# The expert stage of a routed feed-forward kernel: unrolled loop, experts in registers, one row load for each tile

### What does this kernel compute?

```python
x = x + tanh(g_xattn[0]) * xattn(layernorm(x), ctx_1024, ctx_1024, fside, Wq, Wk, Wv, Wo)
x = x + tanh(g_ffn[0]) * ffn(layernorm(x), wr, br, w1, b1, w2, b2)

def ffn(x, wr, br, w1, b1, w2, b2):          # w1 (8, 256, 1024), w2 (8, 1024, 256)
    expert_id = argmax(x @ wr + br, axis=-1)
    h = einsum("bsh,ehf->ebsf", x, w1) + b1[:, None, None, :]
    h = gelu(h, approximate=False)
    y = einsum("ebsf,efh->ebsh", h, w2) + b2[:, None, None, :]
    return einsum("ebsh,bse->bsh", y, one_hot(expert_id, 8))
```

### What was edited?

The expert stage's loop is gone: all 28 steps are unrolled. The experts of eight tiles are packed in one number (three numbers in all) that TensorE, ScalarE and VectorE each read once into registers and take apart there. The transposes of tile s stand in step s between the last chunks instead of at the head of step s+1; steps 0 and 1 have them at the head. Each row tile is loaded once, four tiles ahead, into a ring of eight, and is kept until its output. The gated bias is added to the rows in step s+1, so that the output takes two operations instead of three, and those now stand at the head of VectorE's step. The last tile's hidden values are split by VectorE in two halves, and its second layer waits for each half alone. Weight pieces 7 and 8 are asked for by ScalarE. In each chunk, first and second layer and the order of wide and narrow matmuls stay.

```diff
+        DIGITS = 8
+        QP = -(-NT // DIGITS)
+        assert NE ** DIGITS <= 2 ** 24
+        epad = sb("epad", [P, QP, DIGITS], F32)
+        epow = sb("epow", [P, QP, DIGITS], F32)
         qtab = sb("qtab", [P, QP], I32)
+        qsum = sb("qsum", [P, QP], F32)
...
-        ra = sbi("ra", [P, 2, RW], F32)
-        rb = sbi("rb", [P, 2, RW], F32)
+        rr = sbi("rr", [P, RING, RW], F32)
         xnf = sbi("xnf", [P, 2, D], F32)
         fxh = sbi("fxh", [P, 2, DK, P], F16)
         fxl = sbi("fxl", [P, 2, DK, P], F16)
         hid = sbi("hid", [P, 2, FC, P], F32)
         hh = sbi("hh", [P, 2, FC, P], F16)
         hl = sbi("hl", [P, 2, FC, P], F16)
-        yb = sbi("yb", [P, D], F32)
-        yt = sbi("yt", [P, D], F32)
-        yo = sbi("yo", [P, 2, D], F32)
+        yo = sbi("yo", [P, OUTS, D], F32)
...
-        def fsteps(eng, body):
-            for s in range(FPEEL):
-                body(s, s % GROUP)
-            with eng.Fori(FPEEL // GROUP, NT // GROUP) as q:
-                for r in range(GROUP):
-                    body(GROUP * q + r, r)
-            for s in range(NT - NT % GROUP, NT + FLAG):
-                body(s, s % GROUP)
+        def fsteps(body):
+            for s in range(NT + FLAG):
+                body(s, s % 2)
 
         PAD_SPLIT = (3, 5)
         FIRST = 4
 
         def fhas(s, lag):
-            return not isinstance(s, int) or 0 <= s - lag < NT
+            return 0 <= s - lag < NT
+
+        def experts(eng):
+            regs = [eng.value_load(qtab[0:1, q:q + 1], min_val=0, max_val=NE ** DIGITS - 1) for q in range(QP)]
+            return lambda t: regs[t // DIGITS] // NE ** (t % DIGITS) % NE
...
-        def load_piece(p):
+        def load_piece(p, queue=None):
+            queue = queue or nc.sync
             if p >= 2:
-                nc.sync.wait_ge(w_hi, p - 1)
-                nc.sync.wait_ge(w_lo, p - 1)
+                queue.wait_ge(w_hi, p - 1)
+                queue.wait_ge(w_lo, p - 1)
...
-            def load_rows(t, buf, sems):
-                r = sp.value_load(rtab[0:1, bass.ds(t, 1)], min_val=0, max_val=NE * CAP)
-                if isinstance(t, int) and t == 0:
-                    sp.wait_ge(padded, 16 * (PAD_SPLIT[1] + 1))
-                    sp.wait_ge(pool_padded, 16 * (NE - PAD_SPLIT[1]))
-                    for i in range(ROWS):
-                        sp.wait_ge(row_free[i], 16 * (T // ROWS))
-                sp.dma_start(buf, rowbuf[bass.ds(r, P), :]).then_inc(sems, 16)
-            for t in range(FIRST):
-                wait(sp, f_xn, t - 1)
-                load_rows(t, ra[:, t % 2, :], ld_ra[t % 2])
-                if t in (1, 2):
-                    load_piece(EARLY + t - 1)
-
-            def fbody(s, quad):
-                par = quad % 2
-                if not isinstance(s, int) or FIRST <= s + 1 < NT:
-                    wait(sp, f_xn, s)
-                    load_rows(s + 1, ra[:, 1 - par, :], ld_ra[1 - par])
-                if fhas(s, 4):
-                    t = s - 4
-                    wait(sp, f_yo, t - 1)
-                    wait(sp, f_id, t - 1)
-                    load_rows(t, rb[:, par, :], ld_rb[par])
-                if isinstance(s, int) and s - 1 in AT_FSTEP and AT_FSTEP[s - 1] + 2 < NP:
+            for i in range(ROWS):
+                sp.wait_ge(row_free[i], 16 * (T // ROWS))
+            sp.wait_ge(padded, 16 * (PAD_SPLIT[1] + 1))
+            sp.wait_ge(pool_padded, 16 * (NE - PAD_SPLIT[1]))
+
+            def load_rows(t):
+                r = sp.value_load(rtab[0:1, t:t + 1], min_val=0, max_val=NE * CAP)
+                sp.dma_start(rr[:, t % RING, :], rowbuf[bass.ds(r, P), :]).then_inc(ld_r[t % SEMS], 16)
+            for t in range(SEMS):
+                load_rows(t)
+
+            def fbody(s, par):
+                if s - 1 in AT_FSTEP and AT_FSTEP[s - 1] + 2 < NP:
                     load_piece(AT_FSTEP[s - 1] + 2)
-            fsteps(sp, fbody)
+                if s + SEMS < NT:
+                    sp.wait_ge(f_xn, s + 1)
+                    wait(sp, f_yo, s + SEMS - RING + 1)
+                    load_rows(s + SEMS)
+            fsteps(fbody)
...
-                if fhas(s, 2):
+            def fbody(s, par):
+                if 0 <= s - 2 < NT - 1:
...
+            for p in (EARLY, EARLY + 1):
+                load_piece(p, act)
+            expert = experts(act)
+
+            def fbody(s, par):
                 if fhas(s, 1):
                     t = s - 1
                     act.wait_ge(f_xt, t + 1)
...
                                    ACT.Copy).then_inc(f_xh, 1)
                 if fhas(s, 2):
                     t = s - 2
-                    e = act.value_load(etab[0:1, bass.ds(t, 1)], min_val=0, max_val=NE - 1)
+                    e = expert(t)
...
-            packed = [None]
+            expert = experts(pe)
 
             def part_of(e, at, n):
                 return wflat[:, at:at + (NE - 1) * EXP + n][:, bass.ds(e * EXP, n)]
 
-            def fbody(s, quad):
-                par = quad % 2
-
-                if quad == 0:
-                    group = s // GROUP
-                    packed[0] = pe.value_load(qtab[0:1, bass.ds(group, 1)], min_val=0,
-                                              max_val=NE ** DIGITS - 1)
-
-                def e_of(digit):
-                    return packed[0] // NE ** digit % NE
-                if fhas(s, 1):
-                    t = s - 1
+            def turned(t, k):
+                if k == 0:
                     pe.wait_ge(f_xn, t + 1)
                     wait(pe, f_xl, t - 1)
+                ins = pe.transpose(ps[t % 2][:, k * P:(k + 1) * P], xnf[:, t % 2, k * P:(k + 1) * P], ident[:, :])
+                if k == DK - 1:
+                    ins.then_inc(f_xt, 1)
+
+            def fbody(s, par):
+                if fhas(s, 0) and not fhas(s, 2):
                     for k in range(DK):
-                        ins = pe.transpose(ps[1 - par][:, k * P:(k + 1) * P], xnf[:, 1 - par, k * P:(k + 1) * P],
-                                           ident[:, :])
-                    ins.then_inc(f_xt, 1)
-
-
+                        turned(s, k)
                 if fhas(s, 4):
-                    t = s - 4
-                    e_out = e_of(quad)
-                    if isinstance(s, int) and s < FPEEL:
+                    e_out = expert(s - 4)
+                    if s < FPEEL:
                         pe.wait_ge(w_lo, 2 * e_out + 2)
-                    pe.wait_ge(f_hl, t + 1)
-                    wait(pe, f_yo, t - 1)
+                    wait(pe, f_yo, s - 4 - 1)
                 if fhas(s, 2):
-                    t = s - 2
-                    e_in = e_of(2 + quad)
-                    if isinstance(s, int) and s < FPEEL:
+                    e_in = expert(s - 2)
+                    if s < FPEEL:
                         pe.wait_ge(w_lo, 2 * e_in + 1)
-                    pe.wait_ge(f_xl, t + 1)
-                    wait(pe, f_ge, 2 * (t - 1))
+                    pe.wait_ge(f_xl, s - 2 + 1)
                 for c in range(FC):
+                    half, low = c // (FC // 2), c % (FC // 2)
                     if fhas(s, 2):
-                        hb = ps[2 + 2 * par + c // (FC // 2)]
-                        dst = hb[:, (c % (FC // 2)) * P:(c % (FC // 2) + 1) * P]
+                        t = s - 2
+                        if low == 0:
+                            wait(pe, f_ge, 2 * (t - 2) + half + 1)
+                        dst = ps[2 + 2 * par + half][:, low * P:(low + 1) * P]
                         for k in range(DK):
                             for i, (q, r) in enumerate(((0, fxh), (0, fxl), (1, fxh))):
                                 ins = pe.matmul(dst, part_of(e_in, q * WE + k * F + c * P, P),
                                                 r[:, par, k, :],
                                                 start=(k == 0 and i == 0), stop=(k == DK - 1 and i == 2))
-                        if c % (FC // 2) == FC // 2 - 1:
+                        if low == FC // 2 - 1:
                             ins.then_inc(f_h, 1)
                     if fhas(s, 4):
-
-
+                        t = s - 4
+                        if t < NT - 1:
+                            if c == 0:
+                                pe.wait_ge(f_hl, t + 1)
+                        elif low == 0:
+                            pe.wait_ge(f_last, half + 1)
                         at = 2 * WE + c * 2 * D
                         wide = (ps[6 + par][:, :], hh[:, par, c, :], 2 * D)
                         narrow = (ps[6 + par][:, 0:D], hl[:, par, c, :], D)
...
                                             stop=(c == FC - 1 and i == 1))
                         if c == FC - 1:
                             ins.then_inc(f_y, 1)
-                if isinstance(s, int) and s == FPEEL - 1:
+                    if fhas(s, 0) and fhas(s, 2) and c in (5, 6):
+                        turned(s, c - 5)
+                if s == FPEEL - 1:
```

(128 more changed lines are left out.)

### What does the profiler show before the change?

One profiled execution on the slowest core, in us unless ns is written; L12 is line 12 of the kernel. 1 busy time (PEld: TensorE's weight loads), 2 busy tenths in 40 slices (PEclk: granted clock), 3 DMA queues, 4 the chain that ended last, 5 costly groups with the idle time before them and its releaser, 6 DMA issues.

```text
span 371.2 us, 9904 instructions
## 1 busy us (share of the span) xinstructions
PE 317.5 (86%) x2824; PEld 249.3 (67%) x2825; DVE 269.7 (73%) x723; ACT 218.1 (59%) x847; POOL 154.4 (42%) x136
## 2 busy tenths in 40 slices
PE   4999997988889998998783079999999989999980
PEld 4897765666667876776672066776767767768750
DVE  2799656789898888888866938999975564656642
ACT  1358569995958886877732347776744444344320
POOL 8061022334434443553522404264645463646552
PEclk9999999999999999999997569999999999999997
DMA  6940420340404110000117485767622222221110
GB/s 204 363 144 1 141 87 2 128 129 29 143 29 144 41 34 29 28 28 28 43 45 252 151 280 172 246 212 260 201 72 58 65 57 63 59 66 36 47 38 1
DMA packets 27821, 38.56 MB, mean 104 GB/s; under 512 B 3145, under 2 KB 23717, under 8 KB 27653
## 3 DMA queue, kind: packets, MB, share of 16 engines
q1 hardware_dynamic: 22245, 30.94, 25.7%
q0 software_dynamic: 2016, 4.63, 3.6%
q10 hardware_dynamic: 3520, 2.49, 2.3%
HBM read 32.62 MB, written 6.34 MB: 105 GB/s over the span
## 4 chain that ended last, share of the span: by engine, by line
PE 61%; ACT 13%; DVE 12%; issue 5%; DMA 4%; POOL 2%; SPq 0%; ACTq 0%; DVEq 0%; POOLq 0%
PE ps L907 18%; PE ps L919 15%; ACT WALL L645 8%; PE ps L843 8%; PE ps L809 6%; PE ps L822 3%; DVE ptl L1108 2%; PE ps L762 2%; PE ps L779 2%; PE ps L742 2%; DMA stage<-in_L_ffn_w_dram 2%; ACT WALL L395 2%; DMA WALL<-in_L_xattn_Wk_dram 1%; PE ps L882 1%; POOL WALL L564 1%
## 5 line engine op out<-in xcount | busy, mean ns | idle before, releaser
L907 PE MATMUL ps<-fxh,WALL 128*128 128x128 f16 x736 | 95.0, 223 | 2.9 <-issue 1.5
L645 ACT ACTIVATE WALL<-ps,nb 128x77 f32<-128x77 f32 x256 | 79.1, 368 | 27.7 <-DVE nb L1035 23.5
L709 ACT ACTIVATE hid<-ps,b1c 128x128 f32<-128x128 f32 x184 | 52.6, 371 | 58.0 <-PE ps L907 57.5
L907 PEld LDWEIGHTS ps<-fxh,WALL 128*128 x736 | 66.1, 99 | 26.8 <-issue 6.8
L582 POOL TENSOR_TENSOR hl<-hid,hh 128x1024 f16<-128x1024 f32 x23 | 50.3, 2187 | 77.1 <-DVE hh L1193 77.1
L907 PE MATMUL ps<-fxl,WALL 128*128 128x128 f16 x368 | 73.8, 222 | 0.0
L919 PE MATMUL ps<-WALL,hh 128*128 x184 | 69.4, 381 | 1.8 <-DVE yo L1179 1.8
L564 POOL TENSOR_TENSOR WALL<-WALL,rz 128x1232 f32<-128x1232 f32 x16 | 36.1, 2255 | 66.5 <-DVE rz L1094 66.5
L645 ACT ACTIVATION_READ_ACCUMULATOR WALL<-ps,nb 128x1 f32 x256 | 62.7, 250 | 0.0
L919 PE MATMUL ps<-WALL,hl 128*128 x184 | 49.8, 273 | 0.0
L809 PE MATMUL ps<-WALL,xth 128*128 128x462 f16 (+1 forms) x192 | 48.5, 336 | 0.4 <-ACT WALL L645 0.4
(11 more groups left out here) (145 smaller groups left out, 586.7 us busy)
## 6 DMA issues: line engine op xcount, KB each, us to landing
stage<-in_L_ffn_w_dram SPq DMA_DIRECT2D x16, 1024.0 KB, 5.4
ra<-rowbuf SPq DMA_DIRECT2D x23, 130.0 KB
rb<-rowbuf SPq DMA_DIRECT2D x23, 130.0 KB, 2.2
WALL<-in_x_dram SPq DMA_DIRECT2D x4, 512.0 KB, 10.8
xr<-in_x_dram ACTq DMA_DIRECT2D x16, 128.0 KB, 2.1
WALL<-in_L_xattn_Wq_dram SPq DMA_DIRECT2D x1, 1024.0 KB, 9.7
WALL<-in_L_xattn_Wv_dram SPq DMA_DIRECT2D x1, 1024.0 KB, 10.9
WALL<-in_L_xattn_Wo_dram SPq DMA_DIRECT2D x1, 1024.0 KB, 12.2
```

The costliest lines, as they stand in the source:

```text
L645: ins = act.activation(probs[:, par, h * KEYS:(h + 1) * KEYS], S[g][:, (h - h0) * KEYS:(h - h0 + 1) * KEYS], ACT.Exp, bias=nb[:, h:h + 1], ...
L709: ins = act.activation(hid[:, par, cc, :], ps[2 + 2 * par + g][:, c * P:(c + 1) * P], ACT.Gelu, bias=b1c[:, bass.ds(e * FC + cc, 1)], scal ...
L907: ins = pe.matmul(dst, part_of(e_in, q * WE + k * F + c * P, P), r[:, par, k, :], start=(k == 0 and i == 0), stop=(k == DK - 1 and i == 2))
```

### How fast was the old version?

| | before |
|---|---|
| time, median of 3 runs (lowest to highest) | 372.06 us (370.84 to 373.69) |
| profiled execution, its span | 371.2 us |
| PE busy | 317.5 us (86%) |
| DVE busy | 269.7 us (73%) |
| ACT busy | 218.1 us (59%) |
| POOL busy | 154.4 us (42%) |
| chain that ended last, by engine | PE 61%, ACT 13%, DVE 12%, issue 5%, DMA 4%, POOL 2% |
| L907, first-layer matmuls, 1104 of them | 168.8 us busy |
| L919, second-layer matmuls, 368 of them | 119.2 us busy |

### What happened to the run time?

Slower: a run takes 1.0% more time than it did.

| | before | after |
|---|---|---|
| time, median (lowest to highest), same chip | 372.19 us (370.84 to 373.69) | 375.15 us (374.81 to 375.8) |
| ratio to before, 95% interval | | 1.0104 (1.0072 to 1.0135) |
| profiled execution: its time, its span | span 371.2 us | 375.0 us, span 372.9 us |
| attention stage: GpSimd's last row scatter begins | 205.15 | 206.24 |
| from there to the first first-layer matmul | 11.46 | 17.57 |

The changed kernel is slower by 1.0%. The lower four rows split the two profiled executions: +1.1 us before the expert stage, where the change adds only small constants, +6.1 at its start, -4.0 in its steps (134.3 instead of 138.3), -1.5 at its end, +1.7 in all. The medians differ by 3.0 us; executions of the kernel before lie up to 5 us apart in one set of runs, so single profiles tell where time goes better than how much it is in sum.

A forecast was written before the change was run, and what follows sets the result against it. TensorE was taken to set the time where the change acts. Steps -7.8 us, VectorE's load +1.3, end -2.2, start counted as nothing: -8.7 us, to 363.3 us, range 358 to 369.

The forecast's parts named there:

- the first rows now meet a weight load: Expert stage's start: the first row loads meet a weight load issued from ScalarE; counted with other start terms as nothing together.
- the register reads: Expert stage's start: each engine reads three registers; counted with other start terms as nothing together.
- about 1 us saved for the third tile: Expert stage's start: the third tile's rows no longer queue behind a weight load, about 1 us, set against other start costs.
- the strongest way to a slower kernel: Early weight pieces delay the first tile about 6 us, VectorE passes waits to TensorE; about 376 us, slower by over 1% 0.04.
- The steps: Steps 4 to 24: moved transposes and removed expert read give 5.7 us a step instead of 6.09, saving 7.8 us.
- 1.3 us taken off for VectorE's load: Steps still converting weights: VectorE is busy 28.82 of 30 us, so 1.3 us of the saving is lost.
- the head of the step: TensorE's step beginning: transposes (0.43), restart behind them and, every fourth step, the packed experts' read; 0.8 us a step.
- nothing waits for their result in that step: Transposes put among the matmuls keep their own work, but their result isn't needed in that step; part of 7.8 us saved.
- The end: Last tile: VectorE does the hl subtraction in halves beside the gelu, and one of three output operations leaves; 2.2 us less.

### Why was the prediction wrong?

The forecast was 363.3 us, 8.7 us faster, and the kernel became 3.0 us slower (375.15 us).

**Two orderings inside the change are the main cause, and together they cost about 9.5 us: 6.0 us for xnf put late in VectorE's step, 3.3 us for two weight pieces asked for early.** (xnf is the normalized tile that TensorE turns at the end of a step.) With xnf alone put first again the kernel took 369.24 us, ratio 0.9942 to the kernel before, instead of 1.0104. With the weight request alone put back it took 371.49 us, ratio 1.0014. With both it took 365.84 us, ratio 0.9844 (0.976 to 0.993). Either one alone is as large as the whole measured slowdown, because the change's gain in the steps stands against them.

**The early request.** In the changed kernel ScalarE asks for two 1 MB weight loads at 212.07 and 214.25 us. The last padding rows, which fill up the experts' tiles in memory, and the first row tile have not moved yet then, and the whole expert stage waits for these small transfers. With the early request alone added to the kernel before it took 374.88 us, ratio 1.0100, which shows the same cost from the other side. What the request holds up depends on the order: mostly the padding (landed 7.47 us after its request began, 4.22 with the weights put back) or, where the padding was through, the row load (4.47 us to its use instead of 2.17). The Trainium skill, "DMA: Bandwidth & Descriptors", section "Queues, rings and completion order", says that a DMA engine takes turns between its queues packet by packet; that loads on two queues delay each other fits it, but no run here shows the turns.

**The step that failed at the start:** the sum counted "the first rows now meet a weight load" and the register reads "as nothing together", against about 1 us saved for the third tile. From the last scatter of attention rows to the first first-layer matmul the changed kernel took 17.57 instead of 11.46 us, +6.1: 4.3 of them are the weight request, 1.3 a longer request on GpSimd and 0.6 a register read, both below. The delay by the weights had been named, as the strongest way to a slower kernel (about 6 us, to 376 us, with VectorE's waits passed on to TensorE at each step), and was left out of the sum, at a chance of 0.04 for a kernel slower by over 1%. That way came close to the time measured, partly by luck: its 6 us were one transfer, of which 4.3 came, and its waits in the steps had no price. A row of the kernel before had shown such a delay. There the third tile's row load stood behind a weight load, and VectorE waited 4.22 us for it:

```profile
220.57 0.41 DVE L1160 TENSOR_SCALAR xnf<-ra 128x256 f32<-128x256 f32 x1 [4.22 <-DMA ra<-rowbuf]
```

TensorE was at the first tile's first layer meanwhile (216.61 to 221.0) and then idled 0.78 us at most. The change moved the collision to the first tile, and during that wait TensorE has nothing else to do.

**Two parts of the start that the sum did not have:** the new expert table takes two dependent VectorE operations fewer, so VectorE's split of a loaded weight piece into f16 parts begins at 209.68 us, just before GpSimd's third padding request (210.03) instead of just after it (209.19 behind 208.95). The request then took 2.76 us instead of 0.96. With the weights put back and the split held off by about 0.8 us, it took 0.96 us again and the first matmul came 11.92 instead of 13.23 us after the scatter (kernel times 371.04 and 371.49 us, not clearly apart). The Trainium skill, "SBUF — State Buffer", section "SBUF: two separate sides", says that VectorE and GpSimd share a pair of ports as an exclusive lock for whole instructions, and that GpSimd can't write a transfer's descriptors while VectorE runs an operation that uses both its ports for one input. The split has two inputs in SBUF instead, and for that form the section speaks only of GpSimd operations that read SBUF. The trace shows the same kind of block here: the first of the two splits ends 2.2 to 2.3 us after 209.68, and the request ends about 0.9 us after that. The other part is SyncE's read of the first row number. The kernel before did it ahead of the wait for the padding, the changed kernel does it behind: the first row load begins 0.81 us after the padding has landed instead of 0.18. This is read from the chains and the diff; no run puts it back.

**The steps:** the forecast was 5.7 us each instead of 6.09, -7.8 us over 20 steps, with 1.3 us taken off for VectorE's load, so -6.5. The same 20 steps measured -2.1 us (119.7 instead of 121.8 us, 5.98 each), and late in the stage nothing was gained (24.0 us for four steps, 23.9 before). Another 1.7 us went in the two steps ahead of them, where the forecast had about 1 us for the third tile's rows. Right was that the head of the step (transposes, restart, register read; 0.8 us) can in good part be removed: with xnf put first in VectorE's step and nothing else changed, the 20 steps took 114.6 us, 7.2 less than before, and a late step 5.62 us. The step that failed is "nothing waits for their result in that step": true of the result, but the transposes themselves wait for xnf. The change puts xnf behind the two output operations of VectorE, beside GpSimd's subtraction that makes the low part of the hidden values. There it takes 1.53 us instead of 0.41, and TensorE waits for it in front of the transposes. With xnf first, all 23 took 0.39 to 0.41 us and the time was 369.24 us, ratio 0.9942: 1.6%, 6 us, from one reordering. By the same section of the page, GpSimd's subtraction holds the ports once it has started, and an operation of xnf's kind, which can use both, is blocked to its end. The trace agrees, with the subtraction ending at 327.73 and xnf at 327.88. The same slowdown stood in the kernel before, on the last output operation (1.30 us on average in 240 to 355 us), where nobody on TensorE's path waited for it.

**The end:** the forecast was -2.2 us, from splitting the last tile's hidden values in halves on VectorE and from one output operation less. Measured -1.5 us (16.3 to 14.8 us after the last first-layer matmul). Both work, but the output that frees the second layer's bank stands behind both halves in VectorE's order, so the last second layer began 2.1 us after its first half was ready.

**Together:** with the weight request and xnf both set right the ratio 0.9844 is 5.8 us, where the forecast had 8.7. In that profile the steps and the last first layer gave more than was forecast (130.4 instead of 138.3 us), the end the same 1.5, and the start still cost 1.8 us more than before, about what the GpSimd request and the register read take.

What stays open: the profiled executions differ by 1.7 us and the medians by 3.0, and part of the first (1.1 us) lies before the expert stage. TensorE's granted clock averages 0.83 between 180 and 190 us in the changed kernel (part of that stretch at 1.2 GHz instead of 2.4, after 10 us in which TensorE was busy throughout), where the kernel before has 1.00. It is 0.83 there also in the kernel before with only the weight request moved, so this stretch differs between almost the same programs; what decides it was not tried. From 230 us on to the late steps the clock is 1.00 in both.

### What carries over to other kernels?

Before moving a large load earlier, list the small transfers on the path to the next stage that are still outstanding then, and ask which tile has slack: a prefetch asked for 2.7 us sooner after the last scatter (5.83 instead of 8.52 us), and ahead of two row loads instead of behind them, cost 3.3 us here. When work moves away from the head of a step on one engine, check that its input is made as early in the producer's program order, and which of the producer's operations will then run beside GpSimd: put there one that nobody waits for. A rival that has been priced from the rows needs a stated reason if its chance is put low: here it had 0.04, and no reason stood beside it. And to judge a gain per step, take the same steps on both sides: 5.96 us of late steps against a mean of 6.09 over all looks like a gain, and the late steps had none.

### What did the runs show of the hardware that was not expected?

- An operation of VectorE can be stretched fourfold by where it falls: the 128x256 f32 scale and shift (xnf) took 0.41 us alone and 1.53 us when begun 0.74 us into GpSimd's 2.12 us subtraction. The output operations that read TensorE's result in PSUM took 0.48 us beside the same subtraction, and the bias operation, with two inputs in SBUF, 1.11 us.
- The block works the other way too: GpSimd's request for an indirect transfer took 2.76 us when begun 0.35 us after VectorE's split, and 0.96 us when begun 0.24 us before it.
- A delay at the start is partly given back: in the changed kernel with the weight request put back, the stage starts 4.3 us earlier relative to the last scatter, but the first to the last first-layer matmul takes 136.3 us instead of 134.3.
